# Attention on one core: 17 row maxima of a group ahead instead of 24, value products one group later, short spans in shared banks

### What does this kernel compute?

```python
x = x + 0.5 * ffn(layernorm(x), ...)      # 512 -> 1376 -> 512, each weight with a rank-16 addition
x = x + attn(layernorm(x), Wq, Wk, Wv, Wo)
x = x + 0.5 * ffn(layernorm(x), ...)

# attn: x (2, 1024, 512), 32 heads of 16, 8 key/value heads, rotary embedding on q and k
scores = einsum('bhgtd,bhkd->bhgtk', qg, k) / sqrt(16)
scores = where(causal, scores, finfo(float32).min)
ctx = einsum('bhgtk,bhkd->bhgtd', softmax(scores), v)
out = ctx.reshape(b, t, 512) @ Wo.T
```

### What was edited?

- The spans of a head come in another order, and three pairs of short ones (128+384, 256+256 and 128+384 keys) share a PSUM bank in every group but the first. VectorE waits for both matmuls of a pair before it reduces the first of them, and the bank is released after the second. A masked reduction also waits until the one four uses of its scratch ring earlier is finished.
- 17 maxima in place of 24 are taken two groups ahead. Group 0 takes 65 maxima in place of 72, groups 1 to 13 still 48, group 14 takes 31 in place of 24.
- The layer norm's four scalings of the last tokens move from GpSimd to VectorE, and the value products of these tokens from group 0 to group 1.
- The fractions at which weighing and the turn of the maxima are put in the list change, and so does where in group 14 the output projection begins.

```diff
--- before.py
+++ after.py
@@ -334,11 +334,6 @@
         self.nc.vector.tensor_scalar(self.tokens(t, j), self.tokens(t, j), self.moments[:, j, 0:1],
                                      self.rstd[:, j:j + 1], ALU.subtract, ALU.mult).then_inc(self.x_norm, 1)
 
-    def scale_on_pool(self, pool, t, j):
-        pool.wait_ge(self.rstd_done, t + 1)
-        self.nc.gpsimd.tensor_scalar(self.tokens(t, j), self.tokens(t, j), self.moments[:, j, 0:1],
-                                     self.rstd[:, j:j + 1], ALU.subtract, ALU.mult).then_inc(self.x_norm, 1)
-
     def transpose(self, pe, t, j, bank):
         pe.wait_ge(self.x_norm, TILES * t + j + 1)
         for k in range(DK):
@@ -591,15 +586,22 @@
     QC = E // P
 
     def __init__(self):
-        self.spans = []
-        for n in range(self.RMAX):
-            hh, qt = divmod(n, QT)
-            if P * qt >= BANK:
-                self.spans.append((self.RMAX + HPG * hh + qt - QT // 2, hh, qt, 0, BANK))
-            k0 = P * qt // BANK * BANK
-            self.spans.append((n, hh, qt, k0, P * qt + P - k0))
+        self.spans, self.offset, self.first_of, self.last_of = [], [], [], []
+        for hh in range(HPG):
+            for together in ((0, 2), (-4,), (1, 5), (-5,), (3,), (-6,), (4, 6), (-7,), (7,)):
+                offset = 0
+                for i, qt in enumerate(together):
+                    if qt < 0:
+                        self.spans.append((self.RMAX + HPG * hh - qt - QT // 2, hh, -qt, 0, BANK))
+                    else:
+                        k0 = P * qt // BANK * BANK
+                        self.spans.append((QT * hh + qt, hh, qt, k0, P * qt + P - k0))
+                    self.offset.append(offset)
+                    self.first_of.append(i == 0)
+                    self.last_of.append(i == len(together) - 1)
+                    offset += self.spans[-1][4]
         self.NS = len(self.spans)
-        self.HALF = self.NS // 2
+        self.SPLIT = 17
         units = [(kt, P * kt, BANK - P * kt) for kt in range(BANK // P)]
         units += [(kt, max(BANK, P * kt), T - max(BANK, P * kt)) for kt in range(QT)]
         heads_of = {BANK: 1, 3 * P: 1, 2 * P: 2, P: HPG}
@@ -613,14 +615,14 @@
 
     def order(self, g):
 
-        first, second = range(self.HALF), range(self.HALF, self.NS)
+        first, second = range(self.SPLIT), range(self.SPLIT, self.NS)
         rows = [(1, n) for n in first] if g == 0 else []
         rows += [(1, n) for n in second]
         before = len(rows)
         rows += [(2, n) for n in first]
         exps = [self.units[u][2] * heads + 60 for u, _, heads in self.fills]
         work = [self.spans[n][4] + 80 for _, n in rows]
-        masked_lag, plain_lag, turn_lag = (0.14, 0.10, 0.20) if g else (0.10, 0.07, 0.14)
+        masked_lag, plain_lag, turn_lag = (0.14, 0.10, 0.15) if g else (0.12, 0.08, 0.13)
         items, weighed = [], []
         for n in range(self.NF):
             items.append((sum(exps[:n]) / sum(exps), ("scores", n, 0)))
@@ -652,12 +654,13 @@
 
         QC = self.QC
         if g == 0:
-            return [(at, ("x1", j, 0)) for j, at in enumerate((13, 15, 18, 20))] + \
-                   [(at, ("product", QC + 1, k)) for k, at in enumerate((26, 29, 32, 35))]
+            return [(at, ("scale", j, 0)) for j, at in enumerate((12, 15, 18, 21))] + \
+                   [(at, ("x1", j, 0)) for j, at in enumerate((16, 20, 24, 28))]
         if g > QC + 1:
             return []
         c, shift = g - 1, 4 if g == 1 else 0
-        here = [(0, ("vT", 0, 0)), (2, ("v_T", 0, 0)), (4, ("v_out", 0, 0))] if g == 1 else []
+        here = [(at, ("product", QC + 1, k)) for k, at in enumerate((0, 1, 2, 3))] if g == 1 else []
+        here += [(4, ("vT", 0, 0)), (5, ("v_T", 0, 0)), (7, ("v_out", 0, 0))] if g == 1 else []
         here += [(at + shift, ("product", c, k)) for k, at in enumerate((2, 5, 8, 11))]
         return here + [(13 + shift, ("rotate", c, 0)), (19 + shift, ("part0", c, 0)), (23 + shift, ("part1", c, 0))]
 
@@ -665,6 +668,7 @@
 
         free = [(-self.SRING + n, self.SM + n) for n in range(self.SRING)]
         released = self.NS
+        self.number = {(0, n): n for n in range(self.NS)}
         self.sm, self.after, held = {}, {}, {}
 
         def take(use):
@@ -681,8 +685,16 @@
         for g, items in enumerate(self.orders):
             for what, a, b in items:
                 if what == "row_max" and g + a < NKV:
-                    take(("span", g + a, b))
-                    give(("span", g + a, b))
+                    if self.first_of[b]:
+                        take(("span", g + a, b))
+                    else:
+                        self.sm["span", g + a, b] = self.sm["span", g + a, b - 1][0], None
+                        held["span", g + a, b] = held.pop(("span", g + a, b - 1))
+                    self.number[g + a, b] = released
+                    if self.last_of[b]:
+                        give(("span", g + a, b))
+                    else:
+                        released += 1
                 elif what in ("x1", "wo"):
                     take((what, a))
                     give((what, a))
@@ -785,27 +797,36 @@
     def key_rows(self, dve, slot):
         self.nc.vector.memset(self.k[slot][SROWS:P, :], -1.0).then_inc(self.key_rows_ready, 1)
 
+    def columns(self, g, n):
+
+        first, keys = self.plan.offset[n] if g else 0, self.plan.spans[n][4]
+        return slice(first, first + keys)
+
     def row_max(self, pe, g, n, bank):
 
         _, hh, qt, k0, keys = self.plan.spans[n]
         self.wait_loaded(pe, g, n)
-        self.nc.tensor.matmul(self.psum[:, bank, 0:keys], self.q[g % SLOTS][0:SROWS, hh, P * qt:P * qt + P],
+        self.nc.tensor.matmul(self.psum[:, bank, self.columns(g, n)], self.q[g % SLOTS][0:SROWS, hh, P * qt:P * qt + P],
                               self.k[g % SLOTS][0:SROWS, k0:k0 + keys], start=True, stop=True).then_inc(self.sm_ps, 1)
 
     def reduce(self, dve, g, n, bank):
 
         plan = self.plan
         column, _, _, k0, keys = plan.spans[n]
-        scores, to = self.psum[:, bank, 0:keys], self.rowmax[:, column:column + 1]
+        scores, to = self.psum[:, bank, self.columns(g, n)], self.rowmax[:, column:column + 1]
         if n == 0 and g:
             dve.wait_ge(self.m_parts, g)
         if (g, n) == (0, 0):
             dve.wait_ge(self.const_ready, 4)
-        dve.wait_ge(self.sm_ps, plan.NS * g + n + 1)
+        scored = plan.NS * g + n + (1 if plan.last_of[n] or not g else 2)
         if column >= plan.RMAX:
+            dve.wait_ge(self.sm_ps, scored)
             self.nc.vector.tensor_reduce(to, scores, mybir.AxisListType.X, ALU.max).then_inc(self.sm_free, 1)
         else:
+            if plan.number[g, n] >= plan.SRING:
+                dve.wait_ge(self.sm_free, plan.number[g, n] - plan.SRING + 1)
             dve.sem_inc(self.apart, 1)
+            dve.wait_ge(self.sm_ps, scored)
             self.nc.vector.tensor_tensor_reduce(out=self.unused[:, n % plan.SRING, 0:keys], in0=scores,
                                                 in1=self.mask[:, BANK - keys:BANK], scale=1.0, scalar=NEG,
                                                 op0=ALU.add, op1=ALU.max, accum_out=to).then_inc(self.sm_free, 1)
@@ -1312,7 +1333,7 @@
 
     CTX, PROBS, CC, QC = plan.CTX, plan.PROBS, plan.CC, plan.QC
     spans, units, fills, filled = plan.spans, plan.units, plan.fills, plan.filled
-    NS, HALF, NF, NU = plan.NS, plan.HALF, plan.NF, len(plan.units)
+    NS, SPLIT, NF, NU = plan.NS, plan.SPLIT, plan.NF, len(plan.units)
     heads, norm1 = first.heads, first.norm1
     PROJECTED, LATE = NGROUP - 1, NKV // 2
     FIRST = {0: 0, 1: BANK // P}
@@ -1604,14 +1625,8 @@
 
             def beside(g, u):
 
-                if (g, u) == (0, 2):
+                if (g, u) == (0, 0):
                     norm1.reciprocal_deviation(pool, PROJECTED)
-                    pool.wait_ge(first.stored, 16 * TILES * NGROUP)
-                    norm1.scale_on_pool(pool, PROJECTED, 0)
-                    norm1.scale_on_pool(pool, PROJECTED, 1)
-                if (g, u) == (0, 3):
-                    norm1.scale_on_pool(pool, PROJECTED, 2)
-                    norm1.scale_on_pool(pool, PROJECTED, 3)
                 if 0 < g <= QC + 1 and u == QT:
                     heads.add_sine(pool, PROJECTED, g - 1)
                     heads.lower_parts(pool, (QC + 1) * PROJECTED + g - 1)
@@ -1645,6 +1660,8 @@
             def bank_of(use):
 
                 bank, releases = plan.sm[use]
+                if releases is None:
+                    return bank
                 if releases > 0:
                     pe.wait_ge(sm_free, releases)
                 else:
@@ -1728,7 +1745,7 @@
                 for what, a, b in plan.orders[g]:
                     if what == "scores":
                         scores(g, a)
-                        if (g == NKV - 2 and a >= 24 or g == NKV - 1) and a % 2 == 0:
```

(6 more changed lines are left out.)

### Where does the old version spend its time?

How to read it: one execution, slowest core, us unless ns; L and a number is a source line. 1 busy time by engine, 2 the same in 40 slices (tenths; PEclk the granted TensorE clock), 3 DMA queues, 4 the chain that set the end, 5 groups by cost and what they waited for, 6 DMA issues and landing times.

```text
span 1412.7 us, 19570 instructions
## 1 busy us (share of the span) xinstructions
PE 1353.4 (96%) x7017; PEld 868.0 (61%) x7017; DVE 756.5 (54%) x1950; ACT 527.7 (37%) x992; POOL 294.8 (21%) x319
## 2 busy tenths in 40 slices
PE   4999999999999979999999999999999999999999
PEld 3788888888886633333333333334678888888887
DVE  5443544434447577788888888884442232321212
ACT  3322221222122134666677777776311111111111
POOL 1111142133133131233312111211102111121111
PEclk9999999999999989999999999999999999999999
DMA  5211113334006111432233452353680020110100
GB/s 178 85 45 63 60 31 108 138 144 127 30 18 156 20 37 20 64 63 51 50 52 50 66 151 41 50 127 122 182 295 28 0 90 0 45 46 1 60 1 30
DMA packets 95649, 103.29 MB, mean 73 GB/s; under 512 B 50640, under 2 KB 58832, under 8 KB 94784
## 3 DMA queue, kind: packets, MB, share of 16 engines
q1 hardware_dynamic: 92112, 101.68, 26.8%
q10 hardware_dynamic: 3440, 0.36, 0.2%
HBM read 67.08 MB, written 34.41 MB: 72 GB/s over the span
## 4 chain that ended last, share of the span: by engine, by line
PE 88%; DVE 5%; issue 3%; DMA 1%; ACT 1%; ACTq 1%; POOL 1%; SPq 1%; DVEq 0%; POOLq 0%
PE psum L1811 17%; PE psum L1159 17%; PE psum L1695 9%; PE psum L792 9%; PE psum L1135 9%; PE psum L1785 8%; PE psum L1674 8%; PE psum L468 3%; PE psum L1410 2%; PE psum L345 1%; PE psum L480 1%; DVE masked_scores L809 1%; PE psum L254 1%; DVE rowmax L806 1%; DMA recip_sb<-recips 1%
## 5 line engine op out<-in xcount | busy, mean ns | idle before, releaser
L1844 ACT ACTIVATE probs<-psum 128x512 f32<-128x512 f32 (+1 forms) x608 | 315.0, 579 | 148.2 <-PE psum L1674 143.1
L809 DVE CUSTOM_DVE_ANT_0 masked_scores<-psum,mask 128x128 bf16<-128x128 f32 (+3 forms) x512 | 234.3, 485 | 47.9 <-PE psum L792 42.0
L792 PE MATMUL psum<-k_stack,q_stack 96*128 96x512 bf16 (+3 forms) x768 | 230.2, 333 | 20.3 <-DVE rowmax L809 17.1
L1674 PE MATMUL psum<-q_stack,k_stack 98*128 98x512 bf16 (+1 forms) x608 | 219.4, 375 | 0.3 <-ACT probs L1844 0.3
L806 DVE TENSOR_REDUCE rowmax<-psum 128x1 f32<-128x512 f32 x256 | 176.0, 688 | 24.6 <-PE psum L792 22.9
L1695 PE MATMUL psum<-probs,v_ones 128*32 128x512 f32 (+3 forms) x1536 | 164.7, 501 | 4.6 <-POOL probs L1630 4.6
L792 PEld LDWEIGHTS psum<-k_stack,q_stack 96*128 96x128 bf16 x768 | 71.8, 98 | 155.7 <-DVE rowmax L809 90.6
L1630 POOL TENSOR_SCALAR_AFFINE_SELECT probs<-probs 128x512 f32<-128x512 f32 x128 | 81.8, 639 | 346.3 <-ACT probs L1844 322.6
L2013 DVE SCALAR_TENSOR_TENSOR ffn_hid<-ffn_hid,psum 128x512 f32<-128x512 f32 (+1 forms) x44 | 30.2, 686 | 187.5 <-ACT ffn_hid L1878 187.5
L1636 POOL TENSOR_TENSOR ffn_hidL<-ffn_hid,ffn_hidH 128x512 fp32r<-128x512 f32 (+1 forms) x44 | 56.8, 1292 | 344.4 <-ACT ffn_hidH L1884 344.4
L1674 PEld LDWEIGHTS psum<-q_stack,k_stack 98*128 98x128 bf16 x608 | 57.7, 98 | 96.1 <-ACT probs L1844 68.5
(11 more groups left out here) (158 smaller groups left out, 2583.3 us busy)
## 6 DMA issues: line engine op xcount, KB each, us to landing
q_stack<-q_parts SPq DMA_DIRECT2D x90, 128.0 KB, 4.5
q_parts<-parts SPq DMA_DIRECT2D x48, 128.0 KB, 1.8
ffn_x<-L_attn_x SPq DMA_DIRECT2D x4, 1024.0 KB, 6.2
ffn_res<-L_attn_x SPq DMA_DIRECT2D x4, 1024.0 KB, 8.2
x<-ffn_res SPq DMA_DIRECT2D x16, 256.0 KB, 2.1
context<-ctx_out SPq DMA_DIRECT2D x64, 64.0 KB, 2.4
o_res<-x SPq DMA_DIRECT2D x4, 1024.0 KB, 8.6
ctx_sb<-context SPq DMA_DIRECT2D x16, 256.0 KB, 7.3
```

The lines of the kernel that those rows point to most:

```text
L792: self.nc.tensor.matmul(self.psum[:, bank, 0:keys], self.q[g % SLOTS][0:SROWS, hh, P * qt:P * qt + P], self.k[g % SLOTS][0:SROWS, k0:k0 + ...
L809: self.nc.vector.tensor_tensor_reduce(out=self.unused[:, n % plan.SRING, 0:keys], in0=scores, in1=self.mask[:, BANK - keys:BANK], scale=1. ...
L1674: nc.tensor.matmul(st_tile(g, n), k[slot][0:MROWS, P * kt:P * kt + P], q[slot][0:MROWS, hh:hh + together, q0:q0 + w], start=True, stop=Tru ...
L1844: nc.scalar.activation(probs_tile(g, u)[:, hh:hh + together, 0:units[u][2]], st_tile(g, a), ACT.Exp, scale=DH ** -0.5).then_inc(st_free, 1)
```

### How fast was the old version?

| what | value |
|---|---|
| time, median of 3 executions | 1413.64 us (1410.55 to 1413.99) |
| profiled execution | 1414.45 us |
| its span | 1412.7 us |
| TensorE busy | 1353.4 us (96%) |
| VectorE busy | 756.5 us (54%) |
| ScalarE busy | 527.7 us (37%) |
| GpSimd busy | 294.8 us (21%) |
| attention's groups | about 500 to 990 us of the span |

### What did the forecast say?

TensorE was taken to bound the attention, though not equally: in group 0 it and VectorE hand banks back and forth, neither full. The terms -4 + 1.5 - 4 - 1 - 2 gave about -9.5 us: 1404 us, range 1394 to 1412.

### Faster or slower?

Faster: a run takes 1.3% less time than it did.

The changed kernel takes 1394.9 us (median; 1393.2 to 1397.2) against 1413.4 us in the same comparison: ratio 0.987, 95% interval 0.9852 to 0.9888. That is 18.5 us less, where 9.5 were forecast. The profiled execution of the changed kernel took 1393.2 us, its span 1391.1 us. It is the fastest of its four; the profiled one of the kernel before, 1414.45 us, was slower than all its others. So differences between the two traces come out somewhat larger than those of the medians.

The account below looks back on a forecast made before the run.

Parts of the forecast that it names:

- scalings -4: Group 0: GpSimd's scalings stand before a mask for which the value products idle 4.2 us; on VectorE that goes, -4 us.
- moved work -7: Group 0 loses seven maxima and the value products, and VectorE takes on the scalings: 7 us shorter.
- lower clock -2: Group 0: less time at the low granted clock, 2 us gained.
- moved work coming back: Maxima and value products return where TensorE is full: 6 us in group 1, 2.5 in group 14.
- idle behind VectorE: Shared banks give TensorE room ahead of VectorE: 4 us from 600 to 960 us, 1 more between 560 and 600.
- The forecast's way to the other side: Group 0 shortens by only 4 us, moved work costs 8.5, pair waits eat sharing's gain: 1418 us; slower by over 0.3%: 0.10.

Follow-up runs that it names:

- three traces with the same group 0: The changed kernel, group 0 40.37 us; it with the output weights' load earlier, 41.71 us; it with the turn of the maxima later, 41.09 us.

### Why was the prediction right in direction and half as large as it should be?

The main cause of the 18.5 us is that TensorE waits less for other engines, in two places of about equal size.

The first is the opening of the attention, group 0, which shrank from 52.0 to 40.4 us. The largest part of that is that GpSimd no longer scales the last tokens: with the scalings alone put back on GpSimd, group 0 took 46.0 us and the kernel 1399.8 us, ratio 0.9911 in place of 0.987. Most of the rest is the work that was moved out of it.

The second is groups 1 to 8 and 10 to 13, which shrank by 13.8 us together, 1.55 us in each of groups 2 to 5. From 600 to 960 us TensorE had waited 9.2 us for VectorE's masked reductions to free a bank, and it waits no more. What is left is mostly less time that TensorE counts as busy, some 0.4 us a group (27.17 to 26.78 us in group 6). Its cause stays open: with every span in a bank of its own it was not there with 17 maxima ahead (27.22 us), and partly there with 24 (the whole group took 26.92). Against this stand 6.3 us lost in groups 9, 14 and 15.

Set beside the forecast, in us by the group lengths of the two traces:

| part | forecast | measured |
|---|---|---|
| group 0 (scalings -4, moved work -7, lower clock -2) | -13 | -11.7 |
| moved work coming back (groups 1, 14, 15) | +8.5 | +2.2 |
| idle behind VectorE, from 560 us on (groups 2 to 13) | -5 | -9.6 |

So group 0 was nearly right as a whole, and the two other terms carry the miss. The measured median, 1394.9 us, lies only 0.9 us inside the fast end of the range.

- **GpSimd's scalings delay a mask, and TensorE idles: 4 us, and 2 more for less time at the low clock.** The mechanism was right and the size about right. Put back alone, the scalings bring back a wait of 3.1 us and lengthen group 0 by 4.3 to 5.6 us, as three traces with the same group 0 differ by 1.3. In the 5 us behind the wait the granted clock was 0.50, so part of the low clock, which the forecast had as a general term, stands behind this wait.
- **Group 0 sheds seven maxima and the value products: 7 us.** Undone alone, the maxima cost group 0 2.4 to 3.7 us and the value products 1.6 to 2.9, so 3.9 to 6.6 for both.
- **Both come back at full price elsewhere: 8.5 us.** This term was the largest error. With the value products back in group 0, group 1 took 1.9 us less, not 6. Group 1 as a whole even shrank by 0.8 us: the new order of the spans, alone in the kernel before, takes 2.0 us off it. The 6 had been taken from a share; the products' own row in the kernel before has 4.1 us, and they cost even less than that. The seven maxima cost 1.2 us in group 14, not 2.5. The other 0.8 us of group 14 and the 0.9 of group 15 stay open: the output projection starts elsewhere in group 14 and has one step more there, and this was not undone by itself.
- **Nothing was said of the load of the output weights.** This step was missed on the losing side. The load is issued behind the turn of the maxima, and 17 ahead puts that later in a group. TensorE waited 3.3 us for it and transposed at half clock (421 in place of 272 ns each), and group 9 grew from 30.4 to 33.8 us. With the load issued earlier group 9 took 28.7 us, with 24 maxima ahead 29.8. With 24 ahead in the changed kernel the whole took 1390.4 us, ratio 0.9845, by the point values 3.5 us less than with 17, though the intervals overlap.
- **Shared banks win back 4 to 5 us of some 11 us of idle.** The size of the banks' own share was about right: with a bank for every span the ratio is 0.991 in place of 0.987, about 5.6 us. But these 5.6 us are hardly the idle that the forecast meant: it stays gone without sharing, and from group 6 on TensorE counts as busy all the time with and without. The idle, 9.2 us of waits behind masked reductions, has several cures. The new order of the spans, alone in the kernel before, gave 5.3 us (ratio 0.9958) and left 4.7 us of these waits. Taking 17 maxima ahead moves two pieces of VectorE's work that free no bank away from each other, the rotation of the last tokens' queries and keys and the cut of the finished maxima into parts, from 5.2 to 9.1 us apart: with 24 ahead and a bank for every span a group among 2 to 5 takes 31.2 us, with either shared banks or 17 ahead 29.7 to 30.1. The prediction priced neither the order nor this distance, having taken idle of one kind for the work of one cause.

The forecast's way to the other side did not come: group 0 was to shorten by only 4 us, and the moved work to cost its full 8.5.

Whether the parts of group 0 add up cannot be told. Four changes undone alone (scalings, seven maxima, value products, shared banks) give 13.1 us in group 0 against the changed kernel's trace and 7.7 against the longest of the three with the same group 0, where the whole change gave 11.7. What the earlier places of the layer norm's turned tokens and the lags of group 0 did was not run by itself.

### What carries over to other kernels?

Where an engine with another task also stands in a chain, look at what it does in front of each link: 8.3 us of scalings on a GpSimd that was otherwise little used cost about 5 us of the kernel. That is more than the 3.1 us that TensorE waited, and for the 5 us behind the wait the matmul clock was at half. Waits of one kind can have several cures that replace each other, so undo parts in pairs before calling one the cause: sharing banks was worth about 11 us with 24 maxima ahead and 5.6 with 17. And when a point in a schedule moves, follow what else is issued behind it in a queue: a load that hung on the turn of the maxima took back 3.4 us. Moved work is priced from its own row, not from a share.

### What did the runs show of the hardware?

A VectorE operation on two SBUF operands that starts while a GpSimd operation runs finishes only behind it, in 205 of 206 cases in the ten traces. The merge of the maxima, 128x16 elements, took 0.17 us in all 16 groups of the changed kernel. In the kernel before it took 0.76 to 0.77 us in the five groups where GpSimd was at work, and 0.17 in the other eleven. GpSimd's timeline there:

```profile
636.80 1.16 POOL L538 TENSOR_TENSOR q_rope<-q_rope,parts 128x512 f32<-128x512 f32 x1 [1.30 <-ACT parts L574]
```

It ends at 637.96, the merge at 637.99. With 24 ahead and shared banks it was the same: GpSimd from 626.32 for 1.16 us, the merge from 626.66 for 0.85, so that both end at 627.5. In the changed kernel GpSimd's operation ends at 626.23, before the merge starts at 626.56. The Trainium skill (GPSIMD Engine Reference, section 1, Specifications) lists GpSimd's SBUF interfaces as shared with VectorE, with contention for instructions "with two SBUF inputs"; the traces agree. VectorE was late by this 0.6 us in groups 2 to 5. How much of TensorE's idle it made was not measured: the distance between rotation and cut changed together with it.

One and the same scaling of 128x512 float32 took 2078 ns on GpSimd and 542 on VectorE, 3.8 times. The Trainium skill (GPSIMD Engine Reference, introduction) puts the Vector engine at roughly twice as fast for elementwise arithmetic; for this operation the traces show more.
